# Own instruction orders for the first seven and the last eight steps of a software pipeline

### What is the reference?

```python
# layer 0, for each graph
q, k = x @ Wq + bq, x @ Wk + bk                     # 8 heads
attn = softmax(q k^T / sqrt(32))
out  = sum((attn * (adj == r)) @ (x @ Wv[r] + bv[r]) for r in range(4))
x1 = layernorm(x + out @ Wo + bo)
x2 = layernorm(x1 + gelu(x1 @ W1 + b1) @ W2 + b2)   # 1024 hidden columns
# layer 1
q, k, v = x2 @ Wq, x2 @ Wk, x2 @ Wv
e = leaky_relu(q k^T)
h = softmax(where(adj > 0, e, -9e15)) @ v
o = layernorm(h)
y = layernorm(concat(o, x2) @ Wffn.T) + x2
```

### Which lines change?

`pipeline` runs `steps(n)` for n = 7 to 62 only. Before it each engine runs `first_steps`, after it `last_steps`: the same jobs as steps 0 to 6 and 63 to 70 had, all written out, in an order that differs from engine to engine and from step to step. The banks of the jobs are those of before; which job a bank is waited for is now taken from the order in which TensorE's jobs are written. The operations in each job are unchanged.

```diff
-DEPTH = 7
+FIRST = 7
+LAST = 1
...
-        def pipeline(steps):
-
-            for n in range(PAIRS + DEPTH):
+        def pipeline(first_steps, steps, last_steps):
+
+            first_steps()
+            for n in range(FIRST, PAIRS - LAST):
                 steps(n)
+            last_steps()
...
             @block.tensor
             def _(pe):
+                given_back = {}
+
                 def bank_free(job, m):
-                    if bank_before(job, m):
-                        pe.wait_ge(*bank_before(job, m))
+
+                    b, name, per, k = PE_BANKS[job]
+                    if b in given_back:
+                        pe.wait_ge(*given_back[b])
+                    given_back[b] = S[name], per * m + k
...
+                def first_steps():
+                    value_biases_0(0, (0, 1))
+                    queries_keys_0(0, 'q0', wq0)
+                    queries_keys_0(0, 'k0', wk0)
+                    values_0(0, 0)
+                    scores_0(0)
+                    values_0(0, 1)
+                    transpose_edges(0)
...
+                    queries_keys_0(1, 'q0', wq0)
+                    value_biases_0(1, (2, 3))
+                    value_biases_0(1, (0, 1))
+                    values_0(1, 0)
+                    values_0(1, 1)
+                    queries_keys_0(1, 'k0', wk0)
+                    values_0(1, 2)
+                    attend_0(0, 0)
+                    values_0(1, 3)
+                    attend_0(0, 1)
+                    scores_0(1)
+                    output_projection(0)
+                    queries_keys_0(2, 'k0', wk0)
+                    queries_keys_0(2, 'q0', wq0)
...
+                def last_steps():
...
+                    queries_keys_1(PAIRS - 1, 'k1', wk1)
+                    queries_keys_1(PAIRS - 1, 'q1', wq1)
+                    scores_1(PAIRS - 1)
+                    values_1(PAIRS - 1)
+                    attend_1(PAIRS - 2, 0)
+                    attend_1(PAIRS - 2, 1)
+                    last_product(PAIRS - 2)
+                    attend_1(PAIRS - 1, 0)
+                    attend_1(PAIRS - 1, 1)
+                    last_product(PAIRS - 1)
...
             @block.scalar
             def _(act):
...
+                def first_steps():
...
+                    exp_0(0, 2)
+                    exp_0(0, 3)
+                    probs_high_0(0, 2)
+                    values_high_0(0, 3)
+                    probs_high_0(0, 3)
+                    queries_keys_out_0(1, 'q0', q0, bq_col)
+                    attention_half_0(0, 0)
...
-                pipeline(steps)
+                pipeline(first_steps, steps, last_steps)
```

More of the change, by code:

```diff
@@ L30 @@
 LOWEST = -3e38
[L33 to L63, removed]
+PE_BANKS = {
+    "h_0": (0, "h_gelu", 4, 1),
+    "h_1": (2, "h_gelu", 4, 2),
+    "h_2": (4, "h_gelu", 4, 3),
+    "k1": (1, "k1_sb", 1, 1),
+    "q1": (5, "q1_sb", 1, 1),
+    "o0_0": (1, "o0_added", 2, 1),
+    "s1_0": (5, "p1_max", 4, 1),
+    "s1_1": (0, "p1_max", 4, 2),
+    "s1_2": (2, "p1_max", 4, 3),
+    "s1_3": (3, "p1_max", 4, 4),
+    "o0_1": (6, "o0_added", 2, 2),
+    "h_3": (4, "h_gelu", 4, 4),
+    "s0_0": (6, "p0_exp", 4, 1),
+    "s0_1": (1, "p0_exp", 4, 2),
+    "s0_2": (5, "p0_exp", 4, 3),
+    "s0_3": (0, "p0_exp", 4, 4),
+    "o1_0": (7, "o1_scaled", 2, 1),
+    "v0_0": (2, "v0_lo", 4, 1),
+    "v0_1": (4, "v0_lo", 4, 2),
+    "o1_1": (3, "o1_scaled", 2, 2),
+    "v0_2": (7, "v0_lo", 4, 3),
+    "v0_3": (3, "v0_lo", 4, 4),
+    "edges": (6, "p0_masked", 4, 4),
+    "y0": (2, "x1_ready", 1, 1),
+    "f": (1, "x2_ready", 1, 1),
+    "v1": (4, "v1_lo", 1, 1),
+    "w": (7, "out_ready", 1, 1),
+    "k0": (5, "k0_sb", 1, 1),
+    "q0": (3, "q0_sb", 1, 1),
+}
 SEMAPHORES = {
@@ L410, in store @@
                     sp.dma_start(out[bass.ds(m * G, G)].rearrange("g t d -> t g d"), x2b[:]).then_inc(S["out_stored"], 16)
+                def first_steps():
+                    load_adj0(0)
+                    load_x(0)
+                    load_adj1(0)
+                    load_x(1)
+                    load_adj0(1)
+                    load_adj0(2)
+                    transpose_x(0)
+                    transpose_x(1)
+                    transpose_probs_0(0, 0)
+                    load_x(2)
+                    transpose_probs_0(0, 1)
+                    transpose_attention_0(0)
+                    transpose_x(2)
+                    load_x(3)
+                    transpose_probs_0(1, 0)
+                    transpose_x1(0)
+                    transpose_probs_0(1, 1)
+                    transpose_attention_0(1)
+                    load_adj0(3)
+                    transpose_x(3)
+                    transpose_probs_0(2, 0)
+                    transpose_x1(1)
+                    transpose_probs_0(2, 1)
+                    load_x(4)
+                    transpose_x2(0)
+                    transpose_attention_0(2)
+                    transpose_x(4)
+                    transpose_x1(2)
+                    transpose_probs_0(3, 0)
+                    load_adj1(1)
+                    transpose_x2(1)
+                    transpose_probs_0(3, 1)
+                    load_adj0(4)
+                    transpose_probs_1(0, 0)
+                    load_x(5)
+                    transpose_probs_1(0, 1)
+                    load_adj1(2)
+                    transpose_attention_0(3)
+                    transpose_x(5)
+                    load_x(6)
+                    transpose_attention_1(0)
+                    transpose_probs_0(4, 0)
+                    load_adj0(5)
+                    transpose_x1(3)
+                    transpose_probs_0(4, 1)
+                    transpose_x2(2)
+                    transpose_probs_1(1, 0)
+                    transpose_probs_1(1, 1)
+                    load_adj0(6)
                 def steps(n):
@@ L854, in attention_high_1, with first_steps @@
                     nc.scalar.activation(o1_rows[:, 0], by_chunk(o1[:]), copy).then_inc(S["oT1_hi"], 1)
+                def first_steps():
+                    x_high(0)
+                    queries_keys_out_0(0, 'q0', q0, bq_col)
+                    queries_keys_out_0(0, 'k0', k0, bk_col)
+                    x_high(1)
+                    values_high_0(0, 0)
+                    exp_0(0, 0)
+                    exp_0(0, 1)
+                    probs_high_0(0, 0)
+                    values_high_0(0, 1)
+                    probs_high_0(0, 1)
+                    values_high_0(0, 2)
+                    exp_0(0, 2)
[5 more added lines that the diff above has]
+                    attention_half_0(0, 0)
+                    values_high_0(1, 0)
+                    x_high(2)
+                    queries_keys_out_0(1, 'k0', k0, bk_col)
+                    attention_half_0(0, 1)
+                    attention_high_0(0)
+                    exp_0(1, 0)
+                    values_high_0(1, 1)
+                    probs_high_0(1, 0)
+                    exp_0(1, 1)
+                    values_high_0(1, 2)
+                    probs_high_0(1, 1)
+                    exp_0(1, 2)
+                    probs_high_0(1, 2)
+                    exp_0(1, 3)
+                    values_high_0(1, 3)
+                    probs_high_0(1, 3)
+                    queries_keys_out_0(2, 'k0', k0, bk_col)
+                    x1_high(0)
+                    gelu(0, 0)
+                    hidden_high(0, 0)
+                    queries_keys_out_0(2, 'q0', q0, bq_col)
+                    x_high(3)
+                    gelu(0, 1)
+                    gelu(0, 2)
+                    hidden_high(0, 1)
+                    attention_half_0(1, 0)
+                    hidden_high(0, 2)
+                    gelu(0, 3)
+                    attention_half_0(1, 1)
+                    hidden_high(0, 3)
+                    values_high_0(2, 0)
+                    attention_high_0(1)
+                    exp_0(2, 0)
+                    values_high_0(2, 1)
+                    probs_high_0(2, 0)
+                    exp_0(2, 1)
+                    probs_high_0(2, 1)
+                    exp_0(2, 2)
+                    probs_high_0(2, 2)
+                    exp_0(2, 3)
+                    probs_high_0(2, 3)
+                    values_high_0(2, 2)
+                    values_high_0(2, 3)
+                    x1_high(1)
+                    x2_high(0)
+                    gelu(1, 0)
+                    queries_keys_out_0(3, 'k0', k0, bk_col)
+                    x_high(4)
+                    queries_keys_out_0(3, 'q0', q0, bq_col)
+                    queries_keys_out_1(0, 'k1', k1)
+                    hidden_high(1, 0)
+                    queries_keys_out_1(0, 'q1', q1)
+                    gelu(1, 1)
+                    gelu(1, 2)
+                    hidden_high(1, 1)
+                    attention_half_0(2, 0)
+                    attention_half_0(2, 1)
+                    leaky_1(0, 0)
+                    hidden_high(1, 2)
+                    gelu(1, 3)
```

(424 more changed lines are left out.)

647 lines of the change are left out of this document (629 added, 18 removed).

### What does the profiler show before the change?

One profiled execution on the slowest core, in us unless ns is written; L12 is line 12 of the kernel. 1 busy time (PEld: TensorE's weight loads), 2 busy tenths in 40 slices (PEclk: granted clock), 3 DMA queues, 4 the chain that ended last, 5 costly groups with the idle time before them and its releaser, 6 DMA issues.

```text
span 2362.9 us, 82437 instructions
## 1 busy us (share of the span) xinstructions
PE 2257.5 (96%) x30016; PEld 1832.1 (78%) x30016; DVE 2062.3 (87%) x5580; ACT 2133.4 (90%) x6027; POOL 2006.5 (85%) x2133
## 2 busy tenths in 40 slices
PE   4799999999999999999999999999999999999973
PEld 2578888877878878888888887888888888788762
DVE  5679999999999999999999998999999999899963
ACT  4699999999999999999999999999999999999962
POOL 5678888888988988988888888888888888888863
PEclk8899999999999999999999999999999999999996
DMA  6447767676676776767767777677676676776643
GB/s 169 81 83 124 124 120 125 117 128 121 121 126 119 123 129 115 124 124 120 121 121 129 120 122 128 114 124 131 112 126 125 118 122 122 127 123 120 113 82 63
DMA packets 950390, 280.97 MB, mean 119 GB/s; under 512 B 879073, under 2 KB 949473, under 8 KB 949986
## 3 DMA queue, kind: packets, MB, share of 16 engines
q1 hardware_dynamic: 946816, 273.32, 66.4%
q10 hardware_dynamic: 3170, 2.37, 0.3%
HBM read 40.12 MB, written 16.78 MB: 24 GB/s over the span
## 4 chain that ended last, share of the span: by engine, by line
PE 72%; POOL 6%; ACT 5%; DMA 3%; issue 3%; DVE 1%; SPq 1%; ACTq 0%; POOLq 0%; DVEq 0%
PE bank L475 56%; PE bank L576 8%; PE bank L543 5%; ACT p L775 2%; DMA yT<-x_rows 1%; DMA pT<-p1h 1%; PE bank L526 1%; POOL p0h L1222 1%; PE bank L506 1%; POOL x_rows L1222 1%; POOL p1h L1222 1%; POOL o_rows L1222 1%; ACT L775 1%; POOL x2b L1323 1%; POOL edge_rows L1247 1%
## 5 line engine op out<-in xcount | busy, mean ns | idle before, releaser
L989 DVE TENSOR_TENSOR pm<-pT,bank 128x4096 f16<-128x4096 f16 x256 | 570.3, 2269 | 3.3 <-DMA pT<-p0h 3.3
L475 PE MATMUL bank<-wv,xT 128*128 128x512 f16 (+1 forms) x2304 | 460.1, 345 | 0.0
L775 ACT ACTIVATE p<-bank,p_nmax 128x128 f32<-128x128 f32 x1024 | 365.2, 388 | 4.1 <-DVE p_nmax L980 3.4
L475 PE MATMUL bank<-yT,w 128*128 128x256 f16 x3072 | 358.5, 274 | 7.2 <-DMA yT<-x_rows 4.7
L1222 POOL TENSOR_TENSOR p0h<-p,p0h 128x512 f16<-128x512 f32 x256 | 298.5, 1166 | 59.6 <-ACT p0h L848 59.4
L475 PE MATMUL bank<-w,h 128*128 128x256 f16 x3072 | 347.4, 273 | 0.2 <-POOL h L1222 0.2
L475 PEld LDWEIGHTS bank<-wv,xT 128*128 128x128 f16 x2304 | 213.7, 98 | 163.0 <-issue 17.7
L475 PEld LDWEIGHTS bank<-yT,w 128*128 128x128 f16 x3072 | 296.1, 98 | 45.2 <-issue 10.5
L475 PEld LDWEIGHTS bank<-w,h 128*128 128x128 f16 x3072 | 301.4, 98 | 35.9 <-issue 0.3
L1222 POOL TENSOR_TENSOR h<-h_f,h 128x512 f16<-128x512 f32 (+1 forms) x257 | 300.7, 1170 | 25.4 <-ACT h L744 21.5
L762 ACT ACTIVATE p<-p,p_nmax 128x128 f32<-128x128 f32 x1024 | 318.6, 393 | 0.7 <-DVE p_nmax L974 0.7
(11 more groups left out here) (107 smaller groups left out, 5001.2 us busy)
## 6 DMA issues: line engine op xcount, KB each, us to landing
x_sb<-in_x_dram SPq DMA_DIRECT2D x64, 256.0 KB, 3.0
adj_i<-in_adj_dram SPq DMA_DIRECT2D x128, 128.0 KB, 2.7
out_dram<-x2b SPq DMA_DIRECT2D x64, 256.0 KB, 2.6
xT<-x_rows SPq DMA_TRANSPOSE x128, 3.1
pT<-p0h SPq DMA_TRANSPOSE x128, 4.7
oT<-o_rows SPq DMA_TRANSPOSE x128, 3.1
pT<-p1h SPq DMA_TRANSPOSE x128, 5.9
p<-in_L_gnn_W_dram ACTq DMA_DIRECT2D x1, 1024.0 KB, 5.8
```

The source lines that it names most:

```text
L475: last = nc.tensor.matmul(o, l, r, start=(first and k == 0), stop=(final and k == len(todo) - 1))
L775: last = nc.scalar.activation(p0[r % 2][:, g, c], ps(f"s0_{r}")[:, at:at + P], ACT.Exp, bias=p0_nmax[:, r, g, c:c + 1], accum_out=p0_sum[: ...
L989: V_.tensor_tensor(pm0[g][:, s], pT0[g][:, s].unsqueeze(1).broadcast_to([P, REL, HEADS, P]), edges[:, g].unsqueeze(2).broadcast_to([P, REL ...
```

### How fast was the old version?

| what | value |
|---|---|
| time, median of 3 | 2362.92 us (2362.3 to 2362.99) |
| profiled execution, its own time | 2364.65 us |
| profiled execution, span | 2362.9 us |
| TensorE (PE) busy | 2257.5 us, 96% |
| ScalarE (ACT) busy | 2133.4 us, 90% |
| VectorE (DVE) busy | 2062.3 us, 87% |
| GpSimd (POOL) busy | 2006.5 us, 85% |

### What was expected?

The prediction took the middle to be bound by TensorE, at 0 us. Fill loops -14, start +4 and drain -10 gave -20 us, so 2343 us, with a range of 2321 to 2358.

### Did it help?

The kernel now needs 0.85% more time.

The changed kernel takes 2383.76 us (median of 4, 2379.35 to 2383.98) against 2362.76 us of the kernel before: a ratio of 1.0085, 95% interval 1.0067 to 1.0102. It is 21 us slower. The profiled execution took 2383.81 us, its span is 2382.0 us, 19.1 us more than before. Engine work is unchanged: TensorE is busy for 2258.0 us instead of 2257.5.

What follows compares the result with a forecast made beforehand.

Steps and rivals of the forecast that it cites:

- The start costs 4 us.: Fill: pair 0's last layer-0 probability copy on ScalarE slips 7 us behind a value copy with six weight conversions; charged 4 us.
- Six loops in the fill shorten by 2 to 3 us each, 14 us together.: Fill: softmax, masks and normalizations reached sooner on ScalarE, VectorE and GpSimd shorten six pair-to-pair loops; -14 us together.
- The light loop of 32.8 us: Fill: two layer-0 score groups on TensorE start 32.8 us apart, at 60.38 and 93.14, with little other work then.
- The drain gives 10 us.: Drain: engines that now serve older pairs first give 10 us; the last pair's own two-layer chain can't be split.
- The middle: 0 us.: Middle of the pipeline: bound by TensorE and its order kept, so no change, 0 us.
- The counterargument: Start slips whole 7 us, loops stay 33 us, drain stalls on a late transpose: about 2368 us; slower by over 0.2%: 0.06.
- two late stretches: Drain: two stretches of 30 us in which TensorE stands idle for 10.1 and 15.4 us, 25.5 us in all.

### Why was the prediction wrong?

The forecast was 20 us faster, 2343 us; the kernel became 21 us slower, 2383.76. The main cause: in the new orders of the start, jobs that pair 0 does not need yet stand ahead of the ones it does and wait for loads or for other engines, so the second pair's layer-0 scores start at 77.24 us instead of 60.38, and a pipeline whose middle is bound by TensorE hands these 16.9 us on to the end. With six such jobs of pairs 0, 1 and 2 moved back, and all else as changed, the kernel took 2364.73 us, 1.0008 of the kernel before. The changed kernel with the old start took 2364.31.

- **"The start costs 4 us."** This term failed, in size and in what it counted. It named one wait, the probability copy behind six weight conversions on ScalarE. The copy did slip, by 6.2 us (53.84 instead of 47.69, where the copy put ahead of it began), near the 7 forecast, but two other waits ended later: the edge types of pair 1 held GpSimd until 55.53, and a load held the DMA queue for 25 us, until 55.95. What the copy costs alone was not run; with all three removed the kernel took 2375.03 us, 8.7 less. What it left out was larger: in the trace 11.7 of the 16.9 us are lost by the first score maximum, before that copy. VectorE's first entry, a mask that is only needed in layer 1, waited for a load sent behind all the weights, until 37.16 us; moving it alone gave 2373.3 us, 10.5 less, and with the mask put first in the start of the kernel before, and the new drain, the time was 2371.95 us, 9.1 above the kernel before and 7.6 above the same kernel without that move. GpSimd's order of edge types and low rows put off the first transpose from 7.46 to 13.01 us; turning it round gave 2378.32 us, 5.4 less, in times that overlap those of the changed kernel, and in its trace the second pair's scores were 3.5 us sooner. TensorE began with value biases that landed at 23.44 us, where before it had begun at 15.26; this was not moved alone. These three were to be read off the first two entries of the lists.
- **"Six loops in the fill shorten by 2 to 3 us each, 14 us together."** They did not. From the scores of the second pair to those of the seventh it takes 172.4 us, before 172.1; with the start repaired 171.4. The light loop of 32.8 us that was taken as too long is 32.2 us there. Nearly its whole length is the run of one pair's jobs: in the kernel before, the masks (the products with the edge types) start 20.7 us behind the scores, take 8.9, and the next scores follow 3.2 us later. The new order shortens that run by 0.6 us at most; a third order was not tried.
- **"The drain gives 10 us."** It gave none. From the layer-0 scores of pair 61 to the end the traces show 209.9 us before and 210.4 after. The last part, counted from the layer-1 scores of pair 61, shrank from 110.2 to 107.4 us, but TensorE's idle time in it hardly did (47.6 and 46.8), and the part ahead of it grew from 99.7 to 103.0. With the start as before and the new drain the kernel took 2364.31 us, ratio 1.0007, interval 0.9998 to 1.0017, so a gain of 10 us is excluded. Why the chain of the last pairs did not shorten was not tested.
- **"The middle: 0 us."** Right to within 1.5 us, 1920.5 against 1922.0.
- **The counterargument** was the right one in kind (the start slips, the loops stay) but priced the slip at 7 us. Its own terms, 7 us and a stall in the drain on top of 2363, add to 2370 or more, not to the 2368 that it gives.

The error behind the numbers was to take idle TensorE time (33 us between 20 and 130 us, 25.5 in two late stretches) as something an order could recover. In the fill it was mostly the latency of a single pair's chain. What these orders did to that chain was to put something in front of it.

### What carries over to other kernels?

In the fill and the drain of a pipeline, follow the one pair that is under way, job by job through all lists, and ask of each entry ahead of it what it waits for; an in-order engine or DMA queue turns an early job with a late input into a stop for all that follows. Idle time of the busiest engine there is worth only as much as the chain has gaps. Where the middle is bound by one engine, as here, a delay of the first pairs reaches the end.

### What did the runs show of the hardware?

The granted clock of TensorE changes what one and the same block costs in a poorly filled stretch. In the changed kernel TensorE waits between 77 and 97 us more than it works, and the granted clock from 80 to 100 is 0.64 (before 0.86). From 93 to 97 TensorE is busy for 0.78 us, at a clock of 0.50, the 1.2 GHz level; the block of 36 matmuls ahead of the second pair's attention starts at 96.92, runs without a break, mostly at that level, and takes 6.87 us; from 104 to 106 the clock is 1.00, the 2.4 GHz level. In the run with the mask moved, TensorE is busy for 2.12 of the 4 us from 85 to 89, and the block takes 4.09 us at 1.00. The wait just before the block does not decide it: 3.22 us gave 6.87 and 1.88 gave 4.09, but with the six jobs moved 1.44 gave 5.91, and in the kernel before 2.51 gave 5.88. The Trainium skill, page "TensorE: Matmul & The Clock Gate", Part 1, says that the throttled clock is the default and that activity releases it; the trace of the changed kernel agrees, with 0.50 behind the idle stretch and 1.00 behind the 6.87 us of unbroken work.

The load of the mask landed late not only because it was sent late: sent at 29.97 us, it had been waited for until 37.16, 7.2 us, while the median for loads of this kind over the whole run is 2.6 us. With GpSimd's low rows ahead of its edge types, the first transpose was sent 5.5 us sooner and landed 1.3 sooner (7.5 us after sending instead of 3.3), the value biases were sent 4.9 us sooner and arrived 1 sooner, and the mask's load 2.4 and 3.2. So for the first two, the sending time said little about the arrival. Which transfers held them was not traced.
